# A cross-attention with split keys, column-half value products and another sharing of looks and copies between VectorE and ScalarE

**Trace summary.** One profiled execution on the slowest core, in us unless ns is written; L12 is line 12 of the kernel. 1 busy time (PEld: TensorE's weight loads), 2 busy tenths in 40 slices (PEclk: granted clock), 3 DMA queues, 4 the chain that ended last, 5 costly groups with the idle time before them and its releaser, 6 DMA issues.

```text
span 163.1 us, 2770 instructions; the slowest of 8 cores (159.0 to 163.1 us)
## 1 busy us (share of the span) xinstructions
PE 151.8 (93%) x1064; PEld 124.5 (76%) x1064; DVE 116.0 (71%) x216; ACT 97.6 (60%) x173; POOL 21.9 (13%) x27
## 2 busy tenths in 40 slices
PE   7696899799999999699999999999999999899993
PEld 7454697588888888565997769998647889778992
DVE  0447869899888997574564489835939949999543
ACT  3456759759999881886360041114589899893500
POOL 8201000000000000000000053000824531700000
PEclk9999999999999999999998799999999999999999
DMA  4899999955999979999999999889971000000001
GB/s 111 154 297 346 330 344 328 334 208 167 273 272 323 343 281 294 297 303 344 350 321 338 352 340 346 273 225 354 345 289 57 0 0 0 0 4 0 0 0 64
DMA packets 8884, 36.72 MB, mean 225 GB/s; under 512 B 868, under 2 KB 2404, under 8 KB 7112
## 3 DMA queue, kind: packets, MB, share of 16 engines
q1 hardware_dynamic: 8872, 36.55, 69.3%
HBM read 36.29 MB, written 0.26 MB: 224 GB/s over the span
## 4 chain that ended last, share of the span: by engine, by line
issue 50%; PE 36%; DMA 5%; DVE 4%; SPq 2%; POOL 1%; ACT 0%; POOLq 0%
PE banks L1063 9%; PE banks L1192 5%; DMA resid<-x_dram 5%; PE banks L1169 5%; PE banks L1071 4%; PE banks L1134 4%; DVE stats L583 1%; PE banks L1116 1%; PE banks L1091 1%; PE banks L930 1%; PE banks L1182 1%; PE banks L1104 1%; PE banks L924 1%; POOL rstd L363 1%; SPq L302 1%
## 5 line engine op out<-in xcount | busy, mean ns | idle before, releaser
L363 POOL TENSOR_TENSOR rstd<-variance,power 128x1 f32<-128x1 f32 x4 | 3.3, 821 | 95.9 <-DVE variance L590 95.9
L976 PE MATMUL banks<-vals,probsT 128*128 128x66 f32 x128 | 16.2, 267 | 0.0
L406 ACT ACTIVATE rest<-rest 128x1792 f32<-128x1792 f32 x8 | 13.6, 1703 | 3.2 <-DMA rest<-rest_dram 3.0
L976 PEld LDWEIGHTS banks<-vals,probsT 128*128 128x128 f32 x128 | 15.6, 192 | 0.0
L1063 PE MATMUL banks<-xnT,wqkv 128*128 128x128 f32 x128 | 14.7, 276 | 0.0
L930 PE MATMUL banks<-ones 128*128 128x128 f32 x88 | 13.6, 309 | 1.0 <-DVE ones L624 1.0
L1063 PEld LDWEIGHTS banks<-xnT,wqkv 128*128 128x128 f32 x128 | 14.4, 192 | 0.1
L930 PEld LDWEIGHTS banks<-ones 128*128 128x128 f32 x88 | 12.6, 220 | 2.3 <-issue 1.1
L655 DVE TENSOR_REDUCE rawmax<-banks 128x1 f32<-128x512 f32 x16 | 11.0, 690 | 3.4 <-PE banks L958 3.2
L612 DVE SCALAR_TENSOR_TENSOR keys<-banks,col_biases,keys 64x512 fp32r<-64x512 f32 x16 | 12.0, 750 | 1.9 <-ACT keys L414 1.4
L915 PE MATMUL banks<-cth,wkh 128*128 128x512 f32 x24 | 10.6, 444 | 2.4 <-DVE ctl L604 1.6
(11 more groups left out here) (175 smaller groups left out, 343.8 us busy)
## 6 DMA issues: line engine op xcount, KB each, us to landing
rest<-rest_dram SPq DMA_DIRECT2D x14, 896.0 KB, 13.0
wqkv<-wqkv_dram SPq DMA_DIRECT2D x6, 1024.0 KB, 14.2
wfc_raw<-wfc_dram SPq DMA_DIRECT2D x4, 1024.0 KB, 23.1
wpj_raw<-wpj_dram SPq DMA_DIRECT2D x4, 1024.0 KB, 13.3
wout<-wout_dram SPq DMA_DIRECT2D x1, 2048.0 KB, 26.2
wq<-wq_dram SPq DMA_DIRECT2D x1, 1024.0 KB, 12.3
wo<-wo_dram SPq DMA_DIRECT2D x1, 1024.0 KB, 14.4
ctx_raw<-ctx_dram SPq DMA_DIRECT2D x3, 256.0 KB, 4.8
```

The costliest lines, as they stand in the source:

```text
L406: act.activation(rest[(i + 2) % RING][:], rest[(i + 2) % RING][:], ACT.Copy, scale=0.0, accum_out=nansum[:, B * PAIRS + k - 1:B * PAIRS + ...
L976: mm = pe.matmul(O_ps[g % 2][:, (j % 4) * 2 * VW:(j % 4 + 1) * 2 * VW], probsT[n % 2][:, c * P:(c + 1) * P], pair, start=(c == 0), stop=(c ...
```

**Starting point.**

| | before |
| --- | --- |
| time, median of 3 runs (lowest, highest) | 164.63 us (163.69, 169.0) |
| profiled execution: its time, span of its slowest core | 164.88 us, 163.1 us |
| busy: TensorE matmul, weight load | 151.8 us (93%), 124.5 us (76%) |
| busy: VectorE, ScalarE, GpSimd | 116.0 us (71%), 97.6 us (60%), 21.9 us (13%) |
| DMA | 36.72 MB, mean 225 GB/s |

**Computes.**

```python
q = (layernorm(x) @ Wq + bq)            # x 16x64x512, 16 heads of 32
k, v = ctx @ Wk + bk, ctx @ Wv + bv     # ctx 16x512x384
attn = clip(q @ k.T * scale, -10000, 10000)
attn = softmax(attn)
attn = where(any(isnan(attn)), 1 / Nkv, attn)   # any: over all batches and heads
x = x + (attn @ v) @ Wo + bo
x = x + layernorm(softmax(q2 @ k2.T * scale) @ v2 @ w_out + b_out) * gamma + beta  # self-attention of layernorm(x), 32 heads
h = gelu(qat_lora_linear(layernorm(x), W_fc, ...))   # weights rounded to 8 bits, plus a low-rank part
x = x + qat_lora_linear(h, W_proj, ...)
```

**Change tried.**

- Keys: `k_highs` and `k_lows` each hold a whole unit of 128 rows; a score is three matmuls over 64 rows (high x high, high x low, low x high). One ScalarE and one VectorE operation per key unit take the place of two each. The queries' high parts are no longer copied to a second place.
- Value products: each head of a pair has a matmul of its own, into its own 64 rows of the bank, from 64 columns of the probabilities, with 33 columns of values.
- Looks: VectorE does all 14, two slices in one operation, ahead of the clamp; seven ring buffers. ScalarE does all copies of transposed probabilities.
- The units' order in the second batch, their places in the loop, the split of the second batch's context, and the order of the first and of the later loads change. The loads of `wout` and `wpj` wait for earlier events.
- The uniform fallback is summed from high and low parts, in one iteration. The counts of the idle matmuls (`keep_warm`) change: 24 for 9 at the start, 1 for 2 in iterations 13 to 15, and two new calls of 2.

The core of the diff (left out: names and allocations of semaphores and tensors):

```diff
-RING = 6
-BY_VECTOR = (0, 6, 10)
+RING = 7
+BUFFERS = (4, 5, 0, 1, 2, 3, 6)
 VW = DH + 1
-BY_SCALAR = 10
-NANS = B * PAIRS + RESTS - len(BY_VECTOR)
+NANS = B * PAIRS + RESTS // 2
...
-        keys = [None, early.place("keys1", [P, PAIRS, S], F32R)]
-        uniform_rows = early.place("uniform_rows", [B, D])
+        k_highs, k_lows = ([None, early.place(f"{n}1", [P, DC, S], F32R)] for n in ("k_highs", "k_lows"))
...
-        UNITS = [(kind, b, u) for b in range(B) for kind in ("keys", "values") for u in range(DC)]
-
-        BESIDE = {0: [6], 1: [7], **{n: [n + 6] for n in range(2, 10)}}
-
-
-        SEEN_BESIDE_BY_ACT = {1: (2,), 2: (3,), 3: (4,), 4: (5,), 6: (8,), 7: (9,), 8: (12,), 9: (13,)}
-        SEEN_BESIDE_BY_DVE = {0: 0, 6: 6, 8: 10}
+        UNITS = [(kind, 0, u) for kind in ("keys", "values") for u in range(DC)]
+        UNITS += [("values", 1, 0), ("keys", 1, 0), ("values", 1, 1), ("values", 1, 2), ("keys", 1, 1), ("values", 1, 3), ("keys", 1, 2), ("keys", 1, 3)]
+
+        BESIDE = {0: 6, 1: 7, 3: 8, 4: 9, 5: 10, 6: 11, 7: 12, 8: 13, 9: 14, 11: 15}
+
+
+        SEEN_BESIDE = {0: 0, 1: 2, 3: 4, 5: 6, 6: 8, 8: 10, 10: 12}
+        SPLIT_BESIDE = {1: (0,), 2: (1, 2)}
...
             kind, b, u = UNITS[w]
-            return (k_low, 2 * (4 * b + u + 1)) if kind == "keys" else (v_ready, 4 * b + u + 1)
...
-            for i in (1, 2):
-                sp.dma_start(wk_raw[:, :, WK_PARTS[i]], a["wk"][:, :, WK_PARTS[i]]).then_inc(wk_loaded[i], DMA)
+            sp.dma_start(wk_raw[:, :, WK_PARTS[1]], a["wk"][:, :, WK_PARTS[1]]).then_inc(wk_loaded[1], DMA)
             sp.dma_start(resid[:], a["x"]).then_inc(x_loaded, DMA)
+            sp.dma_start(wk_raw[:, :, WK_PARTS[2]], a["wk"][:, :, WK_PARTS[2]]).then_inc(wk_loaded[2], DMA)
             sp.dma_start(col_biases[:], a["col_biases"]).then_inc(cols_loaded, DMA)
+            sp.dma_start(wq[:], a["wq"]).then_inc(wq_loaded, DMA)
             sp.dma_start(wv_raw[:], a["wv"]).then_inc(wv_loaded, DMA)
-            sp.dma_start(wq[:], a["wq"]).then_inc(wq_loaded, DMA)
             sp.dma_start(ctx_raw[1][:], a["ctx"][:, 1]).then_inc(ctx1_loaded, DMA)
             sp.dma_start(row_biases[0:P:LR, :], a["rows"]).then_inc(rows_loaded, DMA)
             for i in range(RESTS):
                 if i >= RING:
                     sp.wait_ge(*seen(i - RING))
-                sp.dma_start(rest[(i + 2) % RING][:], a["rest"][:, i * REST:(i + 1) * REST]).then_inc(rest_loaded[(i + 2) % RING], DMA)
-                if i == 8:
+                sp.dma_start(buffer(i)[:], a["rest"][:, i * REST:(i + 1) * REST]).then_inc(rest_loaded[i % RING], DMA)
+
+            for piece, last in zip(PIECES, (8, 8, 10, 11, 12, 12)):
+                sp.wait_ge(*seen(last))
+                sp.dma_start(wqkv[:, piece], a["wqkv"][:, piece]).then_inc(wqkv_loaded[piece], DMA)
+                if piece == PIECES[1]:
                     sp.dma_start(wo[:], a["wo"]).then_inc(wo_loaded, DMA)
-            for piece, last in zip(PIECES, (9, 9, 11, 12, 13, 13)):
-                sp.wait_ge(*seen(last))
-                if last > 10:
-                    sp.wait_ge(*seen(11))
-                sp.dma_start(wqkv[:, piece], a["wqkv"][:, piece]).then_inc(wqkv_loaded[piece], DMA)
-
-            sp.wait_ge(q_ready, 1)
             sp.dma_start(aT_raw[:], a["aT"]).then_inc(lora_loaded, DMA)
-
             sp.wait_ge(unit_ready, len(UNITS))
             for i in range(4):
                 sp.dma_start(wfc_raw[:, i, :], a["wfc"][:, i, :]).then_inc(wfc_loaded[i], DMA)
-
+            sp.wait_ge(scores_ready, PAIRS)
+            sp.dma_start(wout[:], a["wout"]).then_inc(wout_loaded, DMA)
             sp.wait_ge(scores_ready, B * PAIRS)
-            sp.dma_start(wout[:], a["wout"]).then_inc(wout_loaded, DMA)
+            sp.wait_ge(uniform_turned, 1)
+            for i in range(4):
+                sp.dma_start(wpj_raw[:, 4 * i:4 * i + 4, 0:D], a["wpj"][:, 4 * i:4 * i + 4, :]).then_inc(wpj_loaded[i], DMA)
             sp.wait_ge(piece_ready, 2)
             sp.dma_start(bfc_raw[:], a["b_fc"]).then_inc(bfc_loaded, DMA)
-            for i in range(4):
-                sp.dma_start(wpj_raw[:, 4 * i:4 * i + 4, 0:D], a["wpj"][:, 4 * i:4 * i + 4, :]).then_inc(wpj_loaded[i], DMA)
             sp.wait_ge(piece_ready, 6)
             sp.dma_start(bpj_raw[:], a["b_pj"]).then_inc(bpj_loaded, DMA)
...
-            def see_rest(i):
-
-                k = seen(i)[1]
-                act.wait_ge(rest_loaded[(i + 2) % RING], (i // RING + 1) * DMA)
-                act.activation(rest[(i + 2) % RING][:], rest[(i + 2) % RING][:], ACT.Copy, scale=0.0,
-                               accum_out=nansum[:, B * PAIRS + k - 1:B * PAIRS + k]).then_inc(seen_by_act, 1)
-
             def unit(w):
                 kind, b, u = UNITS[w]
                 act.wait_ge(unit_ready, w + 1)
                 if kind == "keys":
-                    for e in range(2):
-                        act.activation(keys[b][own(e), 2 * u + e, :], unit_bank(w)[own(e), :], ACT.Identity, bias=bk[own(e), u:u + 1]).then_inc(k_high, 1)
+                    act.activation(k_highs[b][:, u, :], unit_bank(w)[:], ACT.Identity, bias=bk[:, u:u + 1]).then_inc(k_high, 1)
                 else:
                     act.copy(vals[b][:, u, :, 0:DH], unit_bank(w)[:].rearrange("p (h d) -> p h d", h=HEADS)).then_inc(v_ready, 1)
             high_keys_weights(2)
             act.wait_ge(cols_loaded, DMA)
             unit(0)
+            take_norm(0)
             unit(1)
-            take_norm(0)
             unit(2)
             act.wait_ge(wv_loaded, DMA)
             act.copy(wvh[:], wv_raw[:]).then_inc(wv_high, 1)
             act.wait_ge(q_biased, DC)
             act.wait_ge(consts_set, 6)
             for r in range(4):
...
-            act.wait_ge(ctx1_loaded, DMA)
-            for c in range(CC):
-                act.activation(cth[1][:, c, :], ctx_raw[1][:, c, :], ACT.Copy, accum_out=ctxsum[:, c, 1:2]).then_inc(ctx_high, 1)
             def copy_turned(n):
                 act.wait_ge(turned, n + 1)
-                act.wait_ge(pv_ready, n - 1)
-                act.copy(probsT[n % 2][:], T_ps[n % 2][:]).then_inc(copied_by_act, 1)
+                if n >= 2:
+                    act.wait_ge(pv_ready, n - 1)
+                act.copy(probsT[n % 2][:], T_ps[n % 2][:]).then_inc(probs_copied, 1)
+
+            def high_context(c):
+                act.activation(cth[1][:, c, :], ctx_raw[1][:, c, :], ACT.Copy, accum_out=ctxsum[:, c, 1:2]).then_inc(ctx_high, 1)
             unit(5)
+            act.wait_ge(ctx1_loaded, DMA)
             for n in range(B * PAIRS):
                 exponentials(n)
-                if n > BY_SCALAR:
+                if n >= 1:
                     copy_turned(n - 1)
-                for w in BESIDE.get(n, ()):
-                    unit(w)
-                for i in SEEN_BESIDE_BY_ACT.get(n, ()):
-                    see_rest(i)
+                if n in BESIDE:
+                    unit(BESIDE[n])
+                for c in SPLIT_BESIDE.get(n, ()):
+                    high_context(c)
             copy_turned(B * PAIRS - 1)
...
                 if kind == "keys":
-                    dve.wait_ge(k_high, 2 * (4 * b + u + 1))
-                    for e in range(2):
-                        dve.scalar_tensor_tensor(keys[b][own(1 - e), 2 * u + e, :], unit_bank(w)[own(e), :], bk[own(e), u:u + 1],
-                                                 keys[b][own(e), 2 * u + e, :].bitcast(F32), ALU.add, ALU.subtract).then_inc(k_low, 1)
+                    dve.wait_ge(k_high, 4 * b + u + 1)
+                    dve.scalar_tensor_tensor(k_lows[b][:, u, :], unit_bank(w)[:], bk[:, u:u + 1], k_highs[b][:, u, :].bitcast(F32), ALU.add, ALU.subtract).then_inc(k_low, 1)
             def see_rest(i):
-                first, second = rest[(i + 2) % RING], rest[(i + 3) % RING]
-                k = seen(i)[1]
+                first, second = buffer(i), buffer(i + 1)
                 for n in (i, i + 1):
-                    dve.wait_ge(rest_loaded[(n + 2) % RING], (n // RING + 1) * DMA)
-                at_k = NANS - len(BY_VECTOR) + k - 1
-                dve.scalar_tensor_tensor(first[:], first[:], 0.0, second[:], ALU.mult, ALU.mult, accum_out=nansum[:, at_k:at_k + 1]).then_inc(seen_by_dve, 1)
+                    dve.wait_ge(rest_loaded[n % RING], (n // RING + 1) * DMA)
+                at_k = B * PAIRS + i // 2
+                dve.scalar_tensor_tensor(first[:], first[:], 0.0, second[:], ALU.mult, ALU.mult, accum_out=nansum[:, at_k:at_k + 1]).then_inc(rest_seen, 1)
...
                 dve.wait_ge(q_is_high, r + 1)
-                dve.tensor_tensor(low_queries(r), queries(r), high_queries(r, r).bitcast(F32), ALU.subtract).then_inc(q_spread, 1)
-                dve.tensor_copy(high_queries(r, r ^ 2), high_queries(r, r).bitcast(F32)).then_inc(q_spread, 1)
```

(132 more changed lines are left out.)

**Forecast.** TensorE was taken to bound the first attention, busy all 28.00 us. About 4 us net from products, 1.5 ahead of the loop and about 0.5 from thinner last pairs made about 6 us less: 158.6 us, between 155.0 and 163.0.

**Effect.** The edit cost 5.7% of the run time.

The kernel after takes 173.12 us (median of 4 runs, 171.87 to 173.56) against 164.38 us: 1.057 times, 95% interval 1.050 to 1.064, slower by 8.7 us where 6 us less was forecast. The ratio compares the undisturbed executions, 173.45 and 173.56 us after and three of the four before; the other two after, at 171.87 and 172.8 us, had a half of the chip at a lower clock.

What follows compares the result with a forecast made beforehand.

Steps and rivals of the forecast that it cites:

- the sum for the 16 head pairs of the loop: First attention's loop on TensorE: third score product adds 3.7 us, value products in column halves save about 6.5 us.
- the third score product: Scores in the attention loop: one more 512-column product per pair at 0.23 us, 16 times, adds 3.7 us.
- the column halves: Value products in the loop: sixteen half-width records take about 0.58 us against 1.0, so 16 pairs save about 6.5 us.
- The new fallback: Uniform fallback's products on TensorE: with rounded operands they save perhaps 1.5 us.
- thinner last pairs: Last pairs of the attention loop: being thinner, they save about 0.5 us.
- Ahead of the loop: Before the loop: whole-height key operations, four dropped query copies and earlier loads bring first scores forward 1 to 2 us.
- The named rival: Seven pair looks ahead of VectorE's clamp each hold TensorE 2.02 us: 14 us added, 172.6 us; slower given 0.06.
- The steps behind the attention: TensorE chain after the attention: untouched by the change, it only moves forward; its weights are requested earlier too.

**Why the prediction was wrong.**

The forecast was 158.6 us with a range up to 163.0; the kernel took 173.1 us against 164.4 before. Two steps failed: TensorE's clock was put at nothing, and the sum for the 16 head pairs of the loop had both of its terms mis-sized. "At full clock" means below a core whose mean granted clock was 0.997 or more.

**The main cause: on single cores TensorE's clock is halved for 10 to 20 us.** The forecast priced every product at the full clock and never asked what the change does to the clock. In the profiled execution core 5 fell to 1.2 GHz at 80.7 us, at the end of the attention's loop, came back at 101 us, and ended at 171.7 us, while cores at full clock ended at 162.1. In 7 of 8 executions at least one core was at a mean clock of 0.95 or less, and the slowest core is the time. What TensorE did before the fall: from 67 us on, with one unit left to compute, score products over 64 of 128 rows, value products with 33 columns, the fallback's products (4 columns of weights, then 2 columns of values), and one idle matmul per iteration instead of two. The change also adds four idle matmuls behind the loop, but on core 5 they came at 88 and 91 us, when the clock had long fallen. The proof is by the smallest edit: with two idle matmuls instead of one in the last three iterations, all else kept, the same kernel took 166.4 us, and in 10 executions no core's mean clock was below 0.979; a rerun of the unchanged kernel on that chip gave 172.9 us. So about 6.5 of the 8.7 us are this clock.

**No single part of the change is the trigger.** Computing the two heads of a pair in one value product again removed the long fall too (no core of 32 below 0.988), and so did putting the float32 fallback back (166.3 us, none of 80 core spans below 0.99). Each of the three edits puts work into the same last iterations. The 64-row keys alone, on the kernel before, gave 0.97 at the lowest. The reading that fits all four is that the parts together let the clock go; how much work would keep it, and why core 1 kept it with the same instructions, was not measured. The kernel before isn't free of it: in its profiled execution cores 0 and 4 were at half clock for 3.4 us from 88 us on. TensorE's busy share doesn't show it: in the kernel after it is listed as busy for all of the 14 us from 66 to 80, on cores that fall and on cores that don't.

**The loop got longer even at full clock: 16 pairs were said to save 2.8 us and cost more.** The forecast summed +3.7 us for the third score product and -6.5 us for the column halves. Both terms were mis-sized.

- The third score product was priced at 0.23 us, the spacing of equal products. With the new keys alone on the kernel before, one pair with a unit took 4.46 us instead of 3.88, 0.57 us more, and the full-clock cores 166.9 us instead of 160.35. 0.23 is the product; 0.34 are the two changes of tile shape, 0.16 into the 64-row products and 0.2 out of them, which the forecast did not have.
- The column halves came out at the forecast's price by themselves (16 records in 0.58 us forecast, 0.59 measured), but that was subtracted from the 1.00 us that the profile lists for 8 records before. That duration overlaps what follows; from start to start the products took 0.81 us. And the way in costs 0.1 us more. Against the kernel before, the gain is 0.43 + 0.81 - 0.53 - 0.59 = 0.12 us for each pair instead of 0.42; beside the new keys, where the change of shape behind them is paid anyway, it is 0.25. With the column halves alone taken back, the full-clock cores took 165.8 us instead of 162.1: the halves are worth 3.7 us there, not 6.5.
- Together 3.88 - 0.12 + 0.44 = 4.20 us, the measured period. From the first scores to the last, core 1 took 51.99 us before and 55.71 us after: +3.7 us. The new fallback is a gain within that, of 0.9 us at the full clock (163.0 us with the old one, 162.1 with the new) where 1.5 was guessed. Another 0.5 us was forecast from thinner last pairs; no run shows that term by itself, and with the idle matmuls of before put back in these pairs the full-clock cores took 162.8 us, 0.7 us more.

**Ahead of the loop the forecast held, at the low end.** First scores came at 24.9 us instead of 25.8 on core 1, and at 24.9 instead of 26.3 in the median of the eight cores: 0.9 to 1.4 us, forecast 1 to 2.

**The named rival was not what happened.** The looks in front of the clamp were feared to hold TensorE for up to 14 us. In the kernel after TensorE waits 0.7 us from 26 to 90 us, and not for VectorE. The new keys have a part in that: with the key and query operations of before and the looks left to VectorE, TensorE waits 5.3 us, and the full-clock cores take 161.4 us instead of 162.8, where the shorter period (3.76 instead of 4.20 us) promised 7 us less.

**The steps behind the attention** moved as a block, as forecast, only later instead of earlier: on core 1 -0.9 us ahead of the loop, +3.7 us in it, +0.3 us behind it up to the first product of the self-attention, 3.1 us in all, the difference between 159.0 us before and 162.1 us after. The medians of the full-clock cores differ by only 1.8 us, because core 1 was one of the fastest before: cores 3 and 7, at full clock too, took 52.6 and 53.3 us for the loop and not 52.0. ScalarE waits 2.0 and 2.9 us there for slices of `rest`, and on core 1 for none. In the kernel after ScalarE has no looks, and this wait is gone, a gain that the forecast did not have.

**What to carry to other kernels.**

Before making TensorE's work smaller, look at whether the stretch already relies on idle matmuls. If so, part of the saved time may have to be paid back as more of them, ahead of the place where the clock falls; the clocks of all cores in several executions show whether that was enough. Price products from start to start of neighbouring rows, and add a term for each change of tile shape in the loop's order. A change that costs one engine more (here the new keys on TensorE) may be what lets another take new work (here the looks on VectorE). Such a pair has to be judged together: with one half taken back, the loop waits.

**What the runs showed of the hardware that was not expected.**

- A change of TensorE's tile shape costs 0.1 to 0.2 us. In front of 64-column products the four transposes take 0.53 instead of 0.43 us. Into 64-row products it is 0.16 us, with the new keys alone on the kernel before (0.94 instead of 0.81 us for the value products ahead of them, and 0.34 instead of 0.31 us behind the first score product). Out of them it is 0.2 us (starts 0.32 and 0.34 us apart instead of 0.24 and 0.23).
- 16 records of 64 columns of weights and 33 of values take 0.59 us, 0.037 us each, against 0.81 us for 8 records of 128 and 66 (0.10 us each). The records of the two heads of a pair start 0.01 us apart.
- 0.7 us of idle products decided over up to 20 us at half clock. The cores of one execution fared differently: cores 0, 1, 2 and 5 reach the same transposes at 80.2 to 80.7 us, and their mean clocks are 1.00, 1.00, 0.969 and 0.94.
- The kernel before has cores of 158.8 to 162.3 us at full clock. On core 0 ScalarE waits 3.0 us for a slice of `rest` (the row below, with the wait in brackets), and with it exponentials and scores; on core 1 it doesn't. In the kernel after, where ScalarE has no looks, the full-clock cores lie between 161.2 and 163.1 us.

```profile
65.61 1.70 ACT L406 ACTIVATE rest<-rest 128x1792 f32<-128x1792 f32 x1 [3.01 <-DMA rest<-rest_dram]
```
